# New positions in the first layer's schedule for the steps that share one PSUM bank

**Profile.** The page is one execution under the profiler, slowest core; times in us unless marked ns, Lnnn a source line. Parts: engine busy times, 40 slices in busy tenths (PEclk is TensorE's granted clock), DMA queues, the critical chain, the costliest instruction groups (busy, mean ns, idle before and its releaser), DMA issues. The chain is left out here.

```text
span 1159.8 us, 20895 instructions
## 1 busy us (share of the span) xinstructions
PE 988.6 (85%) x7882; PEld 670.0 (58%) x7882; DVE 772.8 (67%) x2108; ACT 472.4 (41%) x829; POOL 48.4 (4%) x60
## 2 busy tenths in 40 slices
PE   2668898989898999648989898998989886899996
PEld 0434555555555556314757666665657575788886
DVE  6776777777777777386657574748797754465643
ACT  1126464746464666425425243333335211223231
POOL 7100000000000000010000000000000000000000
PEclk9889898999898999869999999988999866899996
DMA  4462312222121300000000000000000000000000
GB/s 126 103 106 65 50 45 42 51 38 57 30 66 22 74 14 3 2 2 3 1 1 1 1 1 1 1 4 1 1 1 2 1 1 1 1 19 10 19 10 18
DMA packets 34934, 28.86 MB, mean 25 GB/s; under 512 B 5265, under 2 KB 33649, under 8 KB 34833
## 3 DMA queue, kind: packets, MB, share of 16 engines
q1 hardware_dynamic: 34832, 27.52, 11.3%
HBM read 18.10 MB, written 8.45 MB: 23 GB/s over the span
## 5 line engine op out<-in xcount | busy, mean ns | idle before, releaser
L614 DVE TENSOR_REDUCE l_mx<-ps 128x1 f32<-128x512 f32 (+3 forms) x352 | 214.4, 636 | 79.8 <-PE ps L438 76.9
L530 ACT ACTIVATE l_PT<-ps 128x512 f32<-128x512 f32 x320 | 181.9, 597 | 130.3 <-PE ps L458 128.0
L434 PE MATMUL ps<-l_kS,l_qS 128*128 128x256 bf16 (+3 forms) x512 | 131.3, 308 | 9.3 <-DVE l_mx L614 6.3
L454 PE MATMUL ps<-l_qS,l_kS 128*128 128x384 bf16 (+3 forms) x512 | 123.4, 304 | 10.4 <-DMA l_qS<-l_mT 10.4
L472 PE MATMUL ps<-l_PT,l_va 128*32 128x512 f32 (+3 forms) x1024 | 92.4, 457 | 1.3 <-ACT l_PT L530 1.3
L438 PE MATMUL ps<-maskb,identb 128*128 128x128 bf16 (+2 forms) x352 | 87.1, 248 | 0.0
L434 PEld LDWEIGHTS ps<-l_kS,l_qS 128*128 128x128 bf16 x512 | 45.0, 99 | 71.9 <-DVE l_mx L614 31.8
L458 PE MATMUL ps<-maskb,identb 128*128 128x256 bf16 (+1 forms) x320 | 81.5, 255 | 0.0
L1161 PEld LDWEIGHTS ps<-l_lv,l_PT 128*128 128x128 f32 x512 | 65.7, 205 | 20.3 <-issue 14.9
L1161 PE MATMUL ps<-l_lv,l_PT 128*128 128x65 f32 x512 | 67.1, 288 | 5.5 <-issue 3.5
L454 PEld LDWEIGHTS ps<-l_qS,l_kS 128*128 128x128 bf16 x512 | 46.1, 100 | 37.8 <-DMA l_qS<-l_mT 11.6
(11 more groups left out here) (290 smaller groups left out, 1873.1 us busy)
## 6 DMA issues: line engine op xcount, KB each, us to landing
by_feature<-l_part SPq DMA_DIRECT2D x16, 384.0 KB, 2.4
l_qS<-by_feature SPq DMA_DIRECT2D x96, 64.0 KB
l_kS<-by_feature SPq DMA_DIRECT2D x96, 64.0 KB
out_dram<-xs SPq DMA_DIRECT2D x8, 256.0 KB, 2.4
xs<-in_L_attn_x_dram SPq DMA_DIRECT2D x2, 256.0 KB, 2.7
l_PT<-in_L_ffn_wkv_heavy_dram SPq DMA_DIRECT2D x1, 512.0 KB, 4.7
l_qS<-l_mT SPq DMA_DIRECT2D x32, 12.0 KB
w<-in_L_ffn_W_dram SPq DMA_DIRECT2D x2, 256.0 KB, 10.7
```

The lines of the kernel that those rows point to most:

```text
L434: pe.matmul(ps[:, bank, x * N:(x + 1) * N], lhsT=q[:, h, qt * P:(qt + 1) * P], rhs=k[:, h, 0:N], start=x == 0, stop=False)
L454: pe.matmul(ps[:, bank, c:c + N], lhsT=kS[a][:, h, kt * P:(kt + 1) * P], rhs=qS[a][:, h, kt * P:S], start=c == 0, stop=False)
L530: act.activation(PT[:, n % PT_SLOTS, :], ps[:, BANK_S + (b * N_EXP + n) % SLOTS, :], ACT.Exp).then_inc(exped, 1)
L614: dve.tensor_reduce(mx[:, grp % 2, qt, heads[0]:heads[-1] + 1], ps[:, BANKS_MAX[(b * N_MAX + n) % 3], 0:len(heads) * (qt + 1) * P].rearran ...
```

**Starting point.**

| | before |
|---|---|
| time, median of 3 | 1154.06 us (1151.01 to 1163.77) |
| profiled execution | 1161.59 us, span 1159.8 us |
| granted TensorE clock, mean | 0.93 |
| TensorE busy | 988.6 us (85%) |
| VectorE busy | 772.8 us (67%) |
| ScalarE busy | 472.4 us (41%) |
| GpSimd busy | 48.4 us (4%) |

**Reference program.**

```
xn = layernorm(x)                                    # 8 batches of 512 positions, 128 features
q, k, v = split(xn @ w_qkv.T + b_qkv)                # 16 heads of 8 features
scores = q @ k.T / sqrt(8)  where k_pos <= q_pos:  - (q_pos - k_pos),  else -1e30
out = softmax(scores) @ v ; attn = out @ w_out.T + b_out
shared = square(relu(xn @ Ws1)) @ Ws2 ;  logits = xn @ Wr   # routed experts come later, by the logits
x = x + attn + shared + routed
```

**Change tried.** The positions of the steps that use the common bank are set anew, but for `turn_out`, and those of the normalisation, the lay-out and the maxima with them. The first maximum of a batch moves from -24 to -18.5, and `parts` and `minus_max` follow it. On GpSimd the padding of `va`, `mpart`, `ws1` and `ws2` moves behind the masks, the block matrix, the iota and the bfloat16 identity, and behind a new wait for batch 0's normalised rows. No instruction is added or taken away.

```diff
-MAX_FROM, MAX_STEP = -24, TURN / N_MAX
-PROJECT_AT = (17.8 - 2 * TURN, 24 - 2 * TURN)
+MAX_FROM, MAX_STEP = -18.5, TURN / N_MAX
+PROJECT_AT = (33.8 - 2 * TURN, 45.8 - 2 * TURN)
...
-    yield from ((u - 2 * TURN, "norm", n) for n, u in enumerate((0.5, 2.5, 3.5, 4.6)))
-    yield 11.7 - 2 * TURN, "turn"
+    yield from ((u - 2 * TURN, "norm", n) for n, u in enumerate((12.5, 14.5, 16.5, 17.6)))
+    yield 25.3 - 2 * TURN, "turn"
...
-    yield 31 - 2 * TURN, "lay_out", 0
-    yield 48.2 - 2 * TURN, "lay_out", 1
-    yield 32 - 2 * TURN, "logits"
-    yield 35 - 2 * TURN, "hidden"
-    yield 5.3 - TURN, "v"
+    yield 36.3 - 2 * TURN, "logits"
+    yield 0.3 - TURN, "hidden"
+    yield 8.5 - TURN, "lay_out", 0
+    yield 20.5 - TURN, "lay_out", 1
+    yield 21.8 - TURN, "v"
...
-    yield 55, "out_turn"
-    yield 57.7, "out_project"
+    yield 9.8 + TURN, "out_turn"
+    yield 12.2 + TURN, "out_project"
...
             pool.memset(kS[0][:].bitcast(F32), 0.0).then_inc(rows_clear, 1)
+            pool.affine_select(out=g.maskb[:, 0, :], in_=g.maskb[:, 0, :], compare_op=ALU.is_ge, fill=NEG, base=0,
...
+            pool.iota(g.iota[:], pattern=[[1, 256]], base=0, channel_multiplier=0,
...
+            pool.tensor_copy(g.identb[:], g.ident[:]).then_inc(ident_b, 1)
+            pool.wait_ge(xn_made, upto(0, 1, 1))
             for a in range(2):
                 pool.memset(va[a][:, :, :, HD0:32], 0.0).then_inc(v_set, 1)
             pool.memset(mpart_full[:].bitcast(F32), 0.0).then_inc(m_clear, 1)
...
```

More of the change, by code:

```diff
@@ L318, in _ @@
             pool.memset(kS[0][:].bitcast(F32), 0.0).then_inc(rows_clear, 1)
[L319 to L328, removed]
             pool.affine_select(out=g.maskb[:, 0, :], in_=g.maskb[:, 0, :], compare_op=ALU.is_ge, fill=NEG, base=0,
@@ L344, in _ @@
             pool.tensor_copy(g.identb[:], g.ident[:]).then_inc(ident_b, 1)
+            pool.wait_ge(xn_made, upto(0, 1, 1))
+            for a in range(2):
+                pool.memset(va[a][:, :, :, HD0:32], 0.0).then_inc(v_set, 1)
+            pool.memset(mpart_full[:].bitcast(F32), 0.0).then_inc(m_clear, 1)
+            pool.memset(g.ws1[:, 64:P], 0.0).then_inc(padded, 1)
+            pool.wait_ge(padded, 1)
+            pool.memset(g.ws2[64:P, :], 0.0).then_inc(padded, 1)
+            pool.wait_ge(padded, 2)
+            pool.wait_ge(v_set, 2)
+            for a in range(2):
+                pool.memset(va[a][:, :, :, HD0:HD0 + 1], 1.0).then_inc(v_set, 1)
             for rows in (kS[1], qS[1]):
```

**Effect.** New time over old: 0.9681, so faster.

The changed kernel takes 1116.6 us, the median of four runs (1114.19 to 1119.39), against 1155.36 us for the kernel before on the same chip (1151.01 to 1163.77). The ratio is 0.9681 with a 95% interval of 0.9646 to 0.9715: faster by 3.2%, about 37 us.

The account below looks back on a forecast made before the run. TensorE was taken to set the pace in the first layer's steady part, broken once per batch by a wait for the division. The sum was 1154 - 30 - 6 + 4 = 1122 us, range 1100 to 1144.

Parts of the forecast that it names:

- main cause: Once per batch, VectorE runs the next batch's normalisation before the division that frees the common bank for TensorE's value projection; 20.1 us.
- steady part: First layer's repeating batches after the start: 40 us of waits and lost clock in all, three quarters counted, 30 us gained.
- wait term: TensorE's waits for the last head group's division before the value projection: 20.1 us in six, counted as removable.
- clock term: Granted clock lost around the waits: 0.17 x 20 us = 3.4 us for each of six, 20.4 us.
- six breaks: Once-per-batch stalls of TensorE in the first layer, each said to cost 3.4 us of clock besides its wait.
- The start: Before the first scores: fewer maxima and less of batch 1 ahead, no GpSimd buffers beside the first normalisation; 6 us gained.
- The risk: Maxima's rows only 4.5 positions, about 5 us, ahead of their scores, where the old order had 10; they might land late.
- late landings: Maxima's rows arriving after their scores want them: 4 us taken back from the forecast gain.
- way to 1170 us: Strongest way to slower: each of 32 landings 1.5 us late, 48 us added against 32 gained; slower by over 1%, chance 0.05.

**Why the prediction was right, and which terms were off.**

The forecast was 1122 us (1100 to 1144), the measured time 1116.6 us against 1155.36 us before, a ratio of 0.9681 (0.9646 to 0.9715).

**The main cause is as forecast.** In the kernel before, VectorE had the next batch's normalisation, a chain of 17 small dependent steps, in its queue ahead of the last head group's division, and TensorE stood still until that division had freed the bank for the value projection: 20.1 us in six waits, the longest 3.9 us. With the normalisation alone moved ahead of that place, and the value projection still close behind the division, the kernel gained 17.4 us (1138.28 against 1155.72) and those waits fell to 3.0 us. That is nearly half of the whole gain and the most that any step moved alone has brought.

**The chain's place is not the whole of it.** In the changed kernel with the normalisation put back to its old place, the value projection stood far away and waited no more, but the wait came back at the transposes of the maxima, 22.5 us in seven: the chain stalls whatever user of the bank waits behind it. The kernel was about 9 us slower by the ratios (0.9756 against 0.9681). Yet from the first scores' matmul to the last it took 393.4 us, against 404.8 in the kernel before and 384.8 in the changed one. On that way the normalisation alone gave 17.4 us, the other new positions without it 11.4 us, and all together 20.0: the two cures overlap. Which of the other positions gives the 11.4 us is open.

**The steady part was sized too high.** The forecast counted 30 us: 20.1 us of waits and 20.4 us of clock, taken at three quarters. Measured were the 20.0 us. The wait term came short because 16.0 us in seven stood at the transposes of the maxima, where the kernel before had 1.6 us: the normalisation now stands in VectorE's queue ahead of the splitting of another group's maxima. Against the 20.1 us that is a net of 5.7 us. TensorE's idle time from the first scores to the last fell by about 10 us all the same (36.9 to 26.8), since waits fell that the forecast had not counted: for the maxima's banks from 6.3 to 2.3 us, and ahead of the transposes of the head groups' outputs from 5.3 to 2.0 us. The clock term was too high too. It was counted for six breaks, but only five waits were of 3.9 us, the sixth was of 0.5 us. And the breaks did not go: in the changed kernel the stretch 320 to 340 us has a granted clock of 0.91, where the kernel before had 0.83 in such a stretch. From the first scores to the last the granted clock was 0.96 before and is 0.98; by 0.04 x 404.8 and 0.02 x 384.8 us the clock gave back some 8 us, an estimate.

**The start was sized too low.** The forecast had 6 us; the first scores came 18.5 us earlier (73.2 and 54.7 us). Two causes were shown. The first is GpSimd: with its new order alone the kernel took 1147.87 us against 1155.72, 7.3 us by the ratio. Four normalising operations of VectorE had taken 7.30 us beside GpSimd's memsets and took 1.12 us without them. The Trainium skill, "SBUF — State Buffer", section "Who interferes with whom", says that VectorE and GpSimd share a pair of SBUF ports, that a `tensor_scalar` can use it in its two-port modes, and that the later one is blocked until the other's instruction is done. The trace agrees: one `tensor_scalar` took 6.73 us, through the end of two memsets of 3.51 us each. The second cause the forecast left out: SyncE had issued 13 transfers of batch 1's lay-out ahead of the first maxima's rows of batch 0, and TensorE waited 7.13 us for those rows. With the lay-outs alone moved that wait was gone, the first scores came 6.2 us earlier and the kernel took 1148.37 us against 1151.95. The forecast had seen that wait, 7.1 us, and read it as a risk of the change and not as something it would cure. The first cause alone brought the first scores 9.2 us earlier and the second 6.2 us. What is left of 18.5 us, some 3 us, was not tried alone; with the maxima back at their old position in the changed kernel the first scores came 4.7 us later, which fits the five or six maxima that no longer stand ahead of them.

**The risk did not come.** The forecast took back 4 us for late landings, and its way to 1170 us was a landing late by 1.5 us in all 32 cases. (That way sets 48 us against 32 us gained, which already has the 4 us taken off; without counting them twice it leads to 1166 us.) The waits for those landings were 4.7 us in four, where they had been 10.4 us in four. Most of that fall is the first wait, cured by the lay-outs; behind it there were 3.2 us in three before and 3.8 us in three now. The 4.5 positions that are left suffice nearly always.

The steady part was 10 us too high, the start 12 us too low, and the 4 us taken back were not lost. That these errors cancel for the greater part is luck: the total was closer than its terms.

**What to carry to other kernels.**

When engines share one sorted list of steps, look for long chains of small dependent operations that stand in an engine's in-order queue ahead of a short one on which another engine waits; moving the chain alone gave more here than all the other new positions together (17.4 against 11.4 us from the first scores to the last), since spacing the waiters hands the wait on to the next of them. Two cures of one wait do not add up (20.0 us together), so try each alone and both. A small transfer on the critical path belongs ahead of bulk transfers that are not needed soon. Price the start and the steady part of such a kernel apart, by landmarks in the trace, since a wait seen once at the start and one seen in every batch are cured by different lines.

**What was not expected of the hardware.**

Beside GpSimd memsets even a `tensor_scalar` of 128 x 4 elements took 2.13 and 1.31 us, where it takes 0.17 us in the steady part; they ended at 8.62 and 9.97 us, while two GpSimd memsets of equal size filled 7.23 to 9.94 us, so that each ended as one of the memsets did. The first had started at 6.49 us, while an earlier memset ran until 7.27 us. Two memsets in a row, 12.67 to 19.63 us, held one waiting operation over both: it did not get in between them. And these are memsets, which read nothing.
